# Copying the dense rows as two transfers of eight shares per tile instead of one transfer of 128 rows

**Profile.** One profiled execution on the slowest core, in us unless ns is written; L12 is line 12 of the kernel. 1 busy time (PEld: TensorE's weight loads), 2 busy tenths in 40 slices (PEclk: granted clock), 3 DMA queues, 4 the chain that ended last, 5 costly groups with the idle time before them and its releaser, 6 DMA issues.

```text
span 1182.1 us, 81614 instructions
## 1 busy us (share of the span) xinstructions
PE 769.8 (65%) x36096; PEld 728.9 (62%) x36096; DVE 366.2 (31%) x513; ACT 344.6 (29%) x641; POOL 498.8 (42%) x3334
## 2 busy tenths in 40 slices
PE   4677676676667666566666666676666666666662
PEld 4677666566666666565666656666666656656652
DVE  1233333333323222333233232333333332333331
ACT  2233232233223222233223222323233222332330
POOL 1355443444344433443344434433444344433442
PEclk8899999989998988999999999889998999999997
DMA  9799999999999999999999999999999999999975
GB/s 386 290 394 419 421 422 423 421 420 426 422 426 424 406 387 408 377 409 397 402 397 408 388 401 400 406 382 403 398 398 399 402 403 397 394 399 410 404 292 208
DMA packets 40969, 466.03 MB, mean 394 GB/s; under 512 B 6144, under 2 KB 6144, under 8 KB 8192
## 3 DMA queue, kind: packets, MB, share of 16 engines
q1 hardware_dynamic: 36864, 457.52, 94.6%
q0 software_dynamic: 4096, 8.40, 2.1%
HBM read 226.49 MB, written 247.79 MB: 401 GB/s over the span
## 4 chain that ended last, share of the span: by engine, by line
DMA 74%; PE 14%; POOL 4%; issue 3%; DVE 1%; ACT 1%; SPq 0%; POOLq 0%; DVEq 0%
DMA row_buf<-sparse_dram 41%; DMA out_dram<-row_buf 34%; PE turned_ps L134 8%; PE gram_ps L147 5%; POOL row_buf L236 4%; DVE gram_rows L183 1%; ACT emb_t L208 1%; SPq L103 0%; SPq L99 0%; POOLq L239 0%; POOL out_dram L239 0%; POOLq L233 0%; POOLq L48 0%; DVEq L181 0%
## 5 line engine op out<-in xcount | busy, mean ns | idle before, releaser
L236 POOL COPY row_buf<-gram_rows 128x25 f32<-128x25 f32 (+24 forms) x3200 | 438.7, 194 | 666.4 <-DVE gram_rows L183 666.4
L134 PE MATMUL turned_ps<-ident,row_buf 128*128 128x128 f32 x3328 | 464.5, 306 | 260.0 <-DMA row_buf<-sparse_dram 249.2
L134 PEld LDWEIGHTS turned_ps<-ident,row_buf 128*128 128x128 f32 x3328 | 433.5, 160 | 272.8 <-issue 272.8
L208 ACT COPY emb_t<-turned_ps 128x384 f32<-128x384 f32 (+1 forms) x640 | 343.3, 552 | 815.6 <-PE turned_ps L134 808.0
L147 PEld LDWEIGHTS gram_ps<-emb_t 128*32 128x32 f32 x32768 | 295.4, 109 | 162.2 <-issue 162.2
L147 PE MATMUL gram_ps<-emb_t 128*32 128x25 f32 x32768 | 305.3, 192 | 134.2 <-ACT emb_t L208 122.1
L177 DVE COPY emb_t<-turned_ps 128x384 f32<-128x384 f32 (+1 forms) x384 | 235.3, 635 | 377.8 <-PE turned_ps L134 365.7
L183 DVE STREAM_TRANSPOSE gram_rows<-gram_ps 128x800 f32<-128x800 f32 x128 | 130.2, 1017 | 419.6 <-PE gram_ps L147 419.6
L239 POOL DMA_DIRECT2D out_dram<-dense_dram x128 | 67.2, 525 | 1.9 <-issue 1.9
L208 ACT ACT_TABLE_LOAD x1 | 1.3, 1283 | 1.1 <-PEq L250 1.1
L194 DVE MEMSET emb_t<- 128x768 f32 x1 | 0.7, 698 | 1.5 <-PEq L250 1.5
## 6 DMA issues: line engine op xcount, KB each, us to landing
out_dram<-row_buf SPq DMA_DIRECT2D x128, 1826.5 KB, 29.0
row_buf<-sparse_dram SPq DMA_DIRECT2D x128, 1664.0 KB, 31.4
out_dram<-dense_dram POOLq DMA_DIRECT2D x128, 64.0 KB
```

Source lines behind the costliest of these rows:

```text
L134: last = nc.tensor.transpose(at, row_buf[:, u, f * D:(f + 1) * D], ident[:, :])
L208: nc.scalar.copy(dst, src).then_inc(gathered[c % TBANKS], 1)
L236: last = nc.gpsimd.tensor_copy(row_buf[:, u, at:at + NL - f], gram_rows[u % 2][:, f, f + 1:NF])
```

**Old kernel.**

| | before |
|---|---|
| median of 3 runs | 1185.6 us (1185.05 to 1187.55) |
| profiled execution, own time | 1183.63 us |
| its span | 1182.1 us |
| TensorE busy | 769.8 us (65%) |
| GpSimd busy | 498.8 us (42%) |
| VectorE / ScalarE busy | 366.2 / 344.6 us |
| chain that ended last | DMA 74%, PE 14%, POOL 4%, issue 3% |
| DMA traffic | 466.03 MB, mean 394 GB/s |

**Task.**

```python
# sparse: (16384, 26*128) f32, dense: (16384, 128) f32
emb = sparse_features.reshape(16384, 26, 128)
gram = jnp.einsum('bfd,bgd->bfg', emb, emb)
interactions = gram[:, _IU, _JU]            # 325 pairs, row < column
return jnp.concatenate([sparse_features, interactions, dense_features], axis=1)
```

**Modification.** The rows of a tile are numbered b * 8 + a: share a has the 16 rows with the same a, eight rows apart. The first transfer of a tile copies the first fifteen rows of each of the eight shares (120 rows), the second the last row of each (8 rows). The bytes copied are the same, each row is still 512 bytes, and a program waits for twice as many completions at the end.

```diff
+SHARES = 8
@@
-    dense_t = dense.rearrange("(t p) n -> t p n", p=P)
+
+    dense_s = dense.rearrange("(t b a) n -> t a b n", a=SHARES, b=P // SHARES)
+    dense_out_s = out[:, row_w:].rearrange("(t b a) n -> t a b n", a=SHARES, b=P // SHARES)
@@
-            sp.wait_ge(dense_copied, 16 * tiles)
+            sp.wait_ge(dense_copied, 16 * 2 * tiles)
@@
-                    pool.dma_start(out_t[g * SLOTS + u][:, row_w:], dense_t[g * SLOTS + u]).then_inc(dense_copied, 16)
+                    for first, n in ((0, P // SHARES - 1), (P // SHARES - 1, 1)):
+                        pool.dma_start(dense_out_s[g * SLOTS + u][:, first:first + n],
+                                       dense_s[g * SLOTS + u][:, first:first + n]).then_inc(dense_copied, 16)
```

**Predicted.** The DMA engines, with one or a few laggards setting the end, were taken to bound the kernel: 1185.6 - 21.7 (dense packets off the laggard) + 3 (extra completions, next-slowest engine) = 1167 us, range 1160 to 1207.

**Effect.** Change in run time: +0.73%.

The change made the kernel slower: 1195.39 us (median, 1193.14 to 1196.75) against 1186.57 us for the kernel before beside it, a ratio of 1.0073 with a 95% interval of 1.0049 to 1.0097. The profiled execution after took 1193.14 us with a span of 1191.6 us.

What follows compares the result with a forecast made beforehand.

Steps and rivals of the forecast that it cites:

- the relief that was to outweigh it: Dense copy on GpSimd's queue: engines given only the single rows lose 21.7 us each, and the end moves with them.
- the other side of 1207 us: DMA engines: the slowest, or an equal one, sits among those given fifteen rows; 21.7 us more, 1207 us; slower, chance 0.32.
- One lagging engine sets the pace: End of the kernel: most DMA engines are drained at 1150 to 1160 us; one or a few lag and set the end.
- The two transfers of a tile take the two eights in turn: Dense copy: consecutive eight-share transfers alternate between two groups of eight engines, so one carries 46.5 us per engine, the other 3.1.
- the skew that the forecast was built on: Dense copy: 46.5 us on each engine of one group of eight, 3.1 us on the other, instead of 24.8 us.
- The laggard is in the relieved eight: DMA engines: the slowest is among the eight given only single rows, so it loses 21.7 us; faster, chance 0.60.
- The size of a relief: End of the kernel: it moves by just what the slowest engine's dense packets lose, 21.7 us.
- Extra completions and packets, for which 3 us were kept back: Allowance added to the forecast: 3 us for the extra completions and a next-slowest engine.
- GpSimd hides the second issue: GpSimd: the second issue, about half a microsecond per tile, hides in its idle time.

**Why the prediction was wrong.**

The forecast was 1167 us, faster; measured were 1195.4 us against 1186.6 us before, 8.8 us or 0.73% slower (0.49 to 0.97%). The loss comes from issuing two eight-way transfers in every tile, and the relief that was to outweigh it never took place. The measured time lies between the forecast and the other side of 1207 us, but by neither of their mechanisms; that it is inside the range is luck. The sixteen DMA engines are spoken of below as two eights.

**One lagging engine sets the pace: right.** Sorted by engine, the packets show one sequence that is never idle after about 500 us, before and after the change, and the last row packets of the kernel follow one another on one engine. With two transfers per tile, of fourteen and of two of the sixteen rows of each share, the time was 1209.8 us when the fourteen went to the eight of that engine. It was 1152.8 us when they went to the other eight because the two rows were issued first, and 1155.5 us when they went there because one extra transfer ahead of the loop had moved the turn on.

**The two transfers of a tile take the two eights in turn: this step failed.** The prediction had the fifteen rows on one eight and the single row on the other in every tile. Transfers of fourteen and of two rows per share do take the eights in turn. With fifteen and one they do not: the one-row transfer stays on one eight and does not move the turn, so the fifteen rows change eights from tile to tile. Over two tiles each engine of one eight carries 15 + 1 + 1 = 17 rows and each of the other 15, where the prediction had 30 and 2. No relief of 21.7 us per engine took place, as the skew that the forecast was built on never existed. The Trainium skill, "DMA: Bandwidth & Descriptors", section "Why a DMA increments its semaphore by 16 and not by 1", says that a transfer on fewer than sixteen engines of GpSimd's queue takes consecutive engines from a round-robin cursor. The traces agree in that transfers of fifteen, fourteen, eight and two rows per share move the turn to the other eight, and disagree for the one-row transfer, also after the turn was moved by one: there the measurement decides.

**The laggard is in the relieved eight: also wrong.** It is in the eight that the first transfer of the kernel takes. Had the skew come about as imagined, the large transfer would have loaded the slow engine in every tile, as the kernel with fourteen rows first did at 1209.8 us. The prediction's other side, the slow engine in the loaded eight at 1207 us, was the sounder reading of a true skew.

**The size of a relief: too small.** The prediction let the end move by as much as the slow engine's dense packets take. Exchanging the eights of fourteen and two rows takes (170 + 128 + 9) / 8 = 38.4 us of dense packets off each engine of the slow eight and puts (61 + 15 + 13) / 8 = 11.1 us there (sums of all packets of a size in thousands of ns, over eight engines). These 27 us moved the end by 57 us, 2.1 times as much. This factor is a mean of two unlike sides. Against the two kernels with eight and eight rows (26.5 us of dense packets on each engine, 1195.5 and 1193.8 us, beside kernels before that agree within 1 us), 12 us more on the slow engine cost 14 to 16 us, and 15 us less gave 41 to 43 us. Why a relief gives more than a load costs is open.

**Extra completions and packets, for which 3 us were kept back: too small, and this is the measured loss.** The main cause of the 8.8 us is the second eight-way transfer in every tile. With one eight-way transfer of all sixteen rows the kernel took 1182.8 us (ratio to before 0.9967 to 1.0008). With two eight-way transfers of eight rows each, level over all engines, it took 1195.5 us and, with the turn moved, 1193.8 us (1.0064 to 1.0130, and 1.0049 to 1.0088). With two transfers of 64 rows over all sixteen engines it took 1187.9 us (0.9986 to 1.0039). So the eight-way form alone costs nothing measurable, and neither does a second transfer alone, and uneven rows are not needed for the loss: the pair of eight-way transfers brings it.

Where this time goes can be looked for in the never-idle sequence in 500 to 1100 us, in us per tile (packets overlap by 3 or 4 ns, so the parts add up to a little more than all):

```
kernel                        all    loads   stores   dense
before                        9.11   4.30    4.69     0.19
one eight-way transfer        9.18   4.32    4.76     0.19
after (15 + 1)                9.29   4.30    4.85     0.23
8 + 8                         9.22   4.28    4.78     0.23
8 + 8, turn moved             9.24   4.34    4.76     0.21
```

After the change it needs 0.18 us more per tile; its dense packets are about 0.04 of that and its store packets, which carry the same bytes, 0.16. The two halves of this window differ by up to 0.2 in a part, and the kernel with one eight-way transfer, which is not slower, stands 0.07 above the one before, so the split is no more than a tendency. Over all engines the mean store packet went from 568.8 to 577.2 ns and the mean load packet from 520.7 to 523.5 ns, which is 8.6 and 2.9 us on each engine's 1024 of either, while GpSimd's packets grew by 1.4 us. That does not show that the second transfer lengthens them: the mean lengths move with the pace also where placement alone sets it. With fourteen rows on the slow engine's eight a store packet took 582.2 ns on average, and 562.9 ns with the same two transfers on exchanged eights, at a mean DMA share of 0.98 and 1.00 in 600 to 1100 us. All sixteen engines stay busy at either pace, and their packets grow with it.

Why a second eight-way transfer slows the kernel, and why one does not, stays open. What it adds in packets is small: on the engine that is slow 26.5 us of dense packets for eight and eight rows, and 27.5 us for the change, against 24.9 us before and 24.1 us with one eight-way transfer. These follow the order of fast and slow, but 1.6 and 2.6 us would have to cost 11.5 and 8.8 us, 7 and 3.4 times as much, where the exchange above gave at most 2.8. A kernel with no dense copy at all was not tried.

**GpSimd hides the second issue: right.** Its busy time went from 498.8 to 581.0 us, and it still waited 593.8 us for VectorE; two issues per tile of 64 rows each cost nothing measurable.

**What to carry to other kernels.**

When the DMA engines are busy all the time and the end has a thin tail of transfer, look for a single engine that sets the pace, and find its eight by a pair of runs with the load skewed one way and the other, before a change is built on it. Here six of an engine's eight dense rows less per tile are 0.39 MB of an engine's 466 / 16 = 29.1 MB, 1.3%, and gave 2.7%; the wrong side cost 2.2%. How a transfer is spread is a fact to be read from packet sizes and their order over neighbouring tiles: the transfer with only one row per share was spread by another rule than those with two or more. And that all engines are busy, with longer packets, does not say which of them sets the pace.

**What the hardware showed beyond that.**

- In an eight-way transfer the other eight engines get packets too. Beside the 1024 packets each of 4096 and 3584 bytes stand 1024 of 32 and 1024 of 28 bytes, 4 bytes for each row, 15 and 14 ns each. A tile has 80 packets in GpSimd's queue after the change against 32 before.
- The kernel has two regimes. The slow engine falls behind from the start (in the kernel before, 348 packets of SyncE's queue begun by 200 us against 365 to 371 on the others); the rate holds 423 GB/s meanwhile, and drops to about 399 when it is behind as far as the slots allow, at about 380 us. With fourteen rows on its eight the drop came at about 240 us (413 GB/s and less in the ninth and later slices), with two rows on it the rate stayed between 401 and 425 from the fourth slice to the 38th:

```profile
GB/s 387 304 396 420 424 423 421 422 413 409 404 405 384 397 364 396 399 376 390 405 403 388 394 373 383 401 378 390 393 397 403 388 374 383 387 404 354 403 299 204
```

```profile
GB/s 383 294 369 418 421 423 425 424 424 422 424 423 419 421 416 418 408 413 403 419 418 411 417 406 415 415 405 412 410 406 420 402 420 401 414 410 411 410 376 242
```

The first line is the kernel with fourteen rows first, the second that with two rows first, each over 40 slices of its span. That the slots are what ends the first regime is argued from the lag, not tried. The same skill page says, in "Latency and other measured facts", that engines 7 and 15 are usually slower than the rest; the traces here name no engine and show one, in the eight that is taken first.
